# A new order of the steps of a turn: finer steps for the statistics of x and of the keys, value products in two steps

### What is the reference?

```python
# layer 0: cross attention, 16 heads of 16, ada_ln is a LayerNorm scaled and shifted by silu(cond) @ Wss
xq, xkv = ada_ln(x, cond, Wss_q), ada_ln(ctx, cond, Wss_kv)
q = xq @ Wq + bq;  k, v = split(xkv @ Wkv + bkv)
x = x + softmax(q k^T / 4) v @ Wp + bp
# layer 1: attention to the raw context, then three experts and a gate
nx = layer_norm(x) * gamma + beta
evidence = softmax(nx Wq (ctx Wk)^T / 16) (ctx Wv)
combined = [nx, evidence, cond]
router = softmax(combined @ router_W + router_b)
h = silu(combined @ e_w1 + e_b1)                      # 3 experts x 512
routed = sum_e router_e * (h_e @ e_w2 + e_b2)
g = sigmoid(silu(combined @ gate_w1 + gate_b1) @ gate_w2 + gate_b2)
out = x + g * (routed @ out_w + out_b)
```

### What was edited?

Nothing of the computation is changed; the order of the steps on each engine is.

- The statistics of x and of the keys become separate steps: `aggr` 0 and 1 on VectorE, `power` 0 and 1 on GpSimd. The normalisation of six tiles, before in steps of three and three, is six steps, two in each of slots 2, 3 and 4. The transposes `tr1` (x) come in slot 3 and `trc` (keys) in slot 4; before, both came in slot 5.
- The modulation of keys is split in two steps, each beside one of x in slots 5 and 6; its conversion to the high part is a step of its own (`c_hi`) in slot 7, and the low part (`mod_c_lo`) comes after the hidden step of unit 8, just ahead of the key product.
- Of the router, only the first step stays in slot 7; the rest (`route` 1) moves behind unit 9.
- Each value product is cut into the products with the values (`pvn`) and those with ones (`pvd`), with steps between. The key scores and hidden units of the second half have a hand-made order.
- `ctr` and `ct_hi` move ahead of the softmax's maximum, `ct_lo` between maximum and exponentials.
- x of the pair after the next is loaded at the turn's end, in place of the next pair's at its start.
- Two waits on TensorE are narrowed to the part that is needed.

```diff
         ROW_SLOTS = 8
-        FIRST = [("power", 0), ("norm", 0), ("norm", 1), "split_ab", "trc", "tr1", "mod_c", "mod_c_lo", ("mod_x", 0), ("mod_x", 1), "x_hi", "x_lo",
-                 "kv", "kv_hi", "kv_lo", ("q", 0), ("q", 1), ("q_ev", 0), ("q_ev", 1), "q_hi", "q_lo", "stk", "stq", "split_n", "res", "ctr", "ct_hi", "ct_lo",
-                 "g", "g_hi", "g_lo"]
+        FIRST = [("power", 0), ("power", 1), *[("norm", t) for t in range(TT + 2)], "split_ab", "tr1", "trc", ("mod_c", 0), ("mod_c", 1), "c_hi", "mod_c_lo",
+                 ("mod_x", 0), ("mod_x", 1), "x_hi", "x_lo", "kv", "kv_hi", "kv_lo", ("q", 0), ("q", 1), ("q_ev", 0), ("q_ev", 1),
+                 "q_hi", "q_lo", "stk", "stq", "split_n", "res", "ctr", "ct_hi", "ct_lo", "g", "g_hi", "g_lo", ("load", 0, 1)]
 
         def turn_order(back, ahead):
             order = []
@@ -241,59 +241,79 @@
                 if (back or at >= 0) and (ahead or at <= 0):
                     order.extend((s, 0, at) if isinstance(s, str) else (*s, at) for s in steps)
 
-
-            add("load", at=1)
-            between = {0: [("stats", 0)], 1: [("stats", 1)], 2: [("stats", 2), "power"], 6: ["mod_c_lo", ("mod_x", 0)], 7: [("mod_x", 1)]}
-            behind = {3: [("norm", 0)], 4: [("norm", 1)], 5: ["trc", "tr1", "mod_c"], 7: ["x_hi", "x_lo"]}
-            add(("hid", 0), at=-1)
+            def hidden_unit(*steps):
+                add(*steps, at=-1)
+
+            def score(*units):
+                for u in units:
+                    add(("st", u), ("ex", u))
+
+
+            between = {0: [("stats", 0)], 1: [("stats", 1), ("aggr", 0), ("power", 0)], 2: [("stats", 2), ("aggr", 1), ("power", 1)],
+                       8: ["mod_c_lo"]}
+            behind = {2: [("norm", 0), ("norm", 1)], 3: [("norm", 2), ("norm", 3), "tr1"], 4: [("norm", 4), ("norm", 5), "trc"],
+                      5: [("mod_x", 0), ("mod_c", 0)], 6: [("mod_x", 1), ("mod_c", 1)], 7: ["x_hi", "x_lo", "c_hi"]}
+            hidden_unit(("hid", 0))
             for m in range(ROW_SLOTS):
                 units = range(m * MXU // ROW_SLOTS, (m + 1) * MXU // ROW_SLOTS)
-                add(("hid", m + 1), ("th", m), ("si", m), at=-1)
+                hidden_unit(("hid", m + 1), ("th", m), ("si", m))
                 add(*between.get(m, ()), at=1)
                 if m == 7:
-                    add("route", at=-1)
+                    add(("route", 0), at=-1)
                 add(*[("mxs", u) for u in units], *[("mxr", u) for u in units])
-                add(("hh", m), ("hl", m), at=-1)
+                hidden_unit(("hh", m), ("hl", m))
                 add(*behind.get(m, ()), at=1)
 
-            first = ROW_SLOTS + 1
-            scores = [[] for _ in range(HC)]
-            for u in range(STU):
-                scores[first + u * (HC - first) // STU].append([("st", u), ("ex", u)])
-            add(("hid", first), ("th", ROW_SLOTS), ("si", ROW_SLOTS), at=-1)
+
+            hidden_unit(("hid", 9), ("th", 8), ("si", 8))
+            add(*between[8], at=1)
             add("mt", "mt_hi")
             add("kv", "kv_hi", "kv_lo", at=1)
-            add(("hh", ROW_SLOTS), ("hl", ROW_SLOTS), at=-1)
+            hidden_unit(("hh", 8), ("hl", 8))
             add(("q", 0), at=1)
-            for m in range(first, HC):
-                cuts = {first: (0, 2), first + 1: (0, 1)}.get(m, (1, 2))
-                before, between, after = scores[m][:cuts[0]], scores[m][cuts[0]:cuts[1]], scores[m][cuts[1]:]
-                add(*[s for unit in before for s in unit])
-                if m > first:
-                    add(("hid", m), at=-1)
-                add(("th", m), at=-1)
-                add(*[s for unit in between for s in unit])
-                add(("si", m), at=-1)
-                if m == first:
-                    add(("q", 1), ("q_ev", 0), ("q_ev", 1), at=1)
-                if m == first + 1:
-                    add("q_hi", "q_lo", at=1)
-                if m > HC - 3:
-                    add(("pv", m - (HC - 3)))
-                add(*[s for unit in after for s in unit])
-                add(("hh", m), ("hl", m), at=-1)
-                if m == first + 1:
-                    add("keep", at=-1)
-                if m == HC - 4:
-                    add(("pv", 0))
-                if HC - 3 <= m < HC - 1:
-                    add(("nrm", m - (HC - 3)))
+            score(0, 1)
+            hidden_unit(("th", 9))
+            add(("q", 1), ("q_ev", 0), at=1)
+            hidden_unit(("si", 9))
+            add(("q_ev", 1), at=1)
+            score(2, 3)
+            hidden_unit(("hh", 9), ("hl", 9), ("route", 1), ("hid", 10))
+            score(4, 5)
+            hidden_unit(("th", 10))
+            add("q_hi", "q_lo", at=1)
+            add(("pvn", 0))
+            hidden_unit(("si", 10))
+            score(6)
+            add(("pvd", 0))
+            hidden_unit(("hh", 10), ("hl", 10), ("hid", 11))
+            add(("nrm", 0))
+            score(7, 8)
+            hidden_unit(("th", 11), ("si", 11), ("hid", 12))
+            score(9)
+            add(("pvn", 1))
+            hidden_unit(("hh", 11), ("hl", 11))
+            score(10)
+            add(("pvd", 1))
+            hidden_unit(("th", 12))
+            score(11)
+            hidden_unit(("si", 12), ("hid", 13))
+            add(("nrm", 1))
+            hidden_unit(("hh", 12), ("hl", 12), "keep")
+            score(12)
+            add(("pvn", 2))
+            score(13)
+            add(("pvd", 2))
+            hidden_unit(("th", 13))
+            score(14)
+            hidden_unit(("si", 13))
+            score(15)
+            hidden_unit(("hh", 13), ("hl", 13))
 
             vw = [[("vw", u), ("vw_hi", u), ("vw_lo", u)] for u in range(VWU)]
             add("cond")
             split = [[("ao_hi", g), ("ao_lo", g)] for g in range(4)]
-            add(*split[0], *vw[0], *split[1], ("nrm", 2), *vw[1], ("pv", 3), ("nrm", 3), *vw[2], ("wp", 0), *split[2], *split[3],
-                ("x1", 0), ("ln2s", 0))
+            add(*split[0], *vw[0], *split[1], ("nrm", 2), *vw[1], ("pvn", 3), ("pvd", 3), ("nrm", 3), *vw[2], ("wp", 0),
+                *split[2], *split[3], ("x1", 0), ("ln2s", 0))
             add(("l2", 0), at=-1)
             add(*vw[3], ("wp", 1), ("x1", 1), ("ln2s", 1), *vw[4], *vw[5], "ln2x", *vw[6], *vw[7], "tr2")
             add("stk", "stq", at=1)
@@ -301,9 +321,11 @@
             add(("base", 0), ("gate", 0), ("out", 0), ("l2", 1), at=-1)
             add("nx_hi", "nx_lo", "sc2")
             add(("base", 1), ("gate", 1), ("out", 1), at=-1)
-            add("max2", "exp2")
+            add("ctr", "ct_hi", at=1)
+            add("max2")
+            add("ct_lo", at=1)
+            add("exp2")
             add("res", at=1)
-            add("ctr", "ct_hi", "ct_lo", at=1)
             add("w2")
             add(("l2", 2), ("base", 2), at=-1)
             add("g", at=1)
@@ -313,6 +335,7 @@
             add("g_hi", "g_lo", at=1)
             add("rt")
             add(("base", 3), ("gate", 3), ("out", 3), at=-1)
+            add("load", at=2)
             return order
 ...
             def power1(j, u):
-                due(pool, d_mv, j, TT + 2, TT + 2)
 ...
+                tiles = slice(0, TT) if u == 0 else slice(TT, TT + 2)
+                due(pool, d_mv, j, TT + 2, tiles.stop)
 ...
                 due(act, g_xres, j - 1, 1, 1)
+                due(act, d_st, j - 1, TT + 2, TT + 2)
 ...
             def normalise(j, u):
-                due(act, g_nm, j, 1, 1)
+                due(act, g_nm, j, 2, 1 if u < TT else 2)
                 due(act, pe_trc, j - 1, 1, 1)
                 due(act, pe_tr1, j - 1, KD, KD)
                 due(act, pe_tr2, j - 2, KD, KD)
-                for t in range(TT - 1) if u == 0 else [TT - 1]:
-                    act.activation(xn[:, t, :], xin[:, t, :], ACT.Identity, scale=rstd[:, t:t + 1], bias=shift[:, t:t + 1])\
+                if u < TT:
+                    act.activation(xn[:, u, :], xin[:, u, :], ACT.Identity, scale=rstd[:, u:u + 1], bias=shift[:, u:u + 1])\
                        .then_inc(a_xn, 1)
-                for b in range(2) if u == 1 else []:
-                    act.activation(cn[0:NK, b, :], cin[0:NK, b, :], ACT.Identity, scale=rstd[0:NK, TT + b:TT + b + 1],
-                                   bias=shift[0:NK, TT + b:TT + b + 1]).then_inc(a_xn, 1)
+                else:
+                    act.activation(cn[0:NK, u - TT, :], cin[0:NK, u - TT, :], ACT.Identity, scale=rstd[0:NK, u:u + 1],
+                                   bias=shift[0:NK, u:u + 1]).then_inc(a_xn, 1)
 ...
-            def modulate_c(j, u):
+            def modulate_c(j, k):
                 due(act, pe_trc, j, 1, 1)
+                due(act, d_par, j, 1, 1)
                 due(act, d_kl, j - 1, 1, 1)
 ...
+                for b in range(2):
+                    lo = b * NK
+                    act.activation(kv32[:, k, lo:lo + NK], O[:, k * K2 + lo:k * K2 + lo + NK], ACT.Identity,
```

(85 more changed lines are left out.)

### What did one profiled run look like?

One profiled execution on the slowest core, in us unless ns is written; L12 is line 12 of the kernel. 1 busy time (PEld: TensorE's weight loads), 2 busy tenths in 40 slices (PEclk: granted clock), 3 DMA queues, 4 the chain that ended last, 5 costly groups with the idle time before them and its releaser, 6 DMA issues.

```text
span 1613.4 us, 30483 instructions
## 1 busy us (share of the span) xinstructions
PE 1449.4 (90%) x11642; PEld 1006.2 (62%) x11642; DVE 1052.0 (65%) x2147; ACT 812.6 (50%) x1656; POOL 442.3 (27%) x426
## 2 busy tenths in 40 slices
PE   5848799999999999899999999998999999999997
PEld 3525557575666657576666757576675757566565
DVE  4445557576675857677676757676675757667464
ACT  1325463746455473745556373645547374554442
POOL 1010232324132332423132231414233242313132
PEclk9858899999999999999999999999999999999998
DMA  8120102011110102011110201111010201110000
GB/s 254 56 48 11 42 9 59 4 30 36 30 34 12 55 7 53 12 31 37 23 40 10 57 4 31 36 30 33 14 53 8 59 4 30 36 25 19 5 15 14
DMA packets 70066, 55.16 MB, mean 34 GB/s; under 512 B 27456, under 2 KB 66688, under 8 KB 69920
## 3 DMA queue, kind: packets, MB, share of 16 engines
q1 hardware_dynamic: 52640, 38.81, 9.4%
q10 hardware_dynamic: 17280, 14.40, 3.2%
HBM read 23.84 MB, written 8.62 MB: 20 GB/s over the span
## 4 chain that ended last, share of the span: by engine, by line
issue 31%; PE 30%; DVE 17%; ACT 11%; POOL 5%; DMA 4%; SPq 0%; ACTq 0%; POOLq 0%; DVEq 0%
PE H L1033 8%; PE S L1033 5%; DVE h L999 4%; DVE mx L893 4%; DMA xin<-in_x 4%; PE M L1033 3%; PE O L1033 3%; PE S L1185 3%; DVE acc L1015 2%; POOL hs L514 2%; ACT xn L591 2%; PE O L1202 2%; PE DN L1202 2%; POOL x1k L519 2%; PE DN L1033 2%
## 5 line engine op out<-in xcount | busy, mean ns | idle before, releaser
L514 POOL TENSOR_TENSOR hs<-h,hs 128x512 f16<-128x512 f32 x224 | 258.4, 1156 | 475.5 <-ACT hs L722 475.5
L1033 PE MATMUL H<-nx,w_n 128*128 128x512 f16 x1344 | 328.4, 380 | 31.2 <-DVE h L999 31.0
L999 DVE SCALAR_TENSOR_TENSOR h<-h,H 128x512 f32<-128x512 f32 x224 | 153.1, 683 | 208.7 <-ACT h L716 208.5
L1033 PEld LDWEIGHTS H<-nx,w_n 128*128 128x128 f16 x1344 | 124.2, 98 | 156.6 <-DVE h L999 46.0
L722 ACT ACTIVATE hs<-h 128x512 f16<-128x512 f32 x224 | 140.8, 629 | 133.1 <-DVE h L999 133.1
L1033 PE MATMUL H<-wt,vw 121*128 121x256 f16 x1344 | 183.8, 272 | 0.0
L662 ACT ACTIVATE probs<-S 120x512 f32<-120x512 f32 x256 | 145.7, 598 | 58.6 <-PE S L1185 58.4
L1033 PEld LDWEIGHTS H<-wt,vw 121*128 121x128 f16 x1344 | 130.8, 97 | 64.1
L716 ACT ACTIVATE h<-H 128x512 f32<-128x512 f32 x224 | 131.1, 585 | 69.4 <-PE H L1033 69.4
L1033 PE MATMUL S<-w_ev,ct 128*120 128x512 f16 (+1 forms) x768 | 160.6, 355 | 1.8
L893 DVE TENSOR_REDUCE mx<-S 128x4 f32<-128x480 f32 x256 | 154.8, 646 | 11.2 <-PE S L1163 10.8
(11 more groups left out here) (256 smaller groups left out, 2163.3 us busy)
## 6 DMA issues: line engine op xcount, KB each, us to landing
qst<-feat SPq DMA_DIRECT2D x192, 64.0 KB, 2.0
xin<-in_x ACTq DMA_DIRECT2D x16, 512.0 KB, 4.3
out<-x1k SPq DMA_DIRECT2D x16, 512.0 KB, 2.9
kst<-kvx SPq DMA_DIRECT2D x384, 15.0 KB, 1.8
cin<-in_ctx ACTq DMA_DIRECT2D x16, 240.0 KB, 4.8
probs<-in_L_xcond_e_w SPq DMA_DIRECT2D x6, 512.0 KB, 8.8
hs<-in_L_xcond_e_w SPq DMA_DIRECT2D x4, 512.0 KB, 10.5
qst<-mth SPq DMA_DIRECT2D x16, 128.0 KB, 3.0
```

The source lines that it names most:

```text
L514: nc.gpsimd.tensor_tensor(hs[:, 1, m, :], h32[:, m % 2, :], hs[:, 0, m, :], ALU.subtract).then_inc(g_hl, 1)
L999: nc.vector.scalar_tensor_tensor(h32[:, m % 2, :], h32[:, m % 2, :], 1.0, HB[m % 2][:, :], ALU.add, ALU.mult)\
L1033: mm = nc.tensor.matmul(bank, lhsT, rhs, start=first and n == 0, stop=last and n == len(pairs) - 1)
```

### What were the times without the change?

| what | value |
|---|---|
| time, median of 3 runs | 1616.98 us (1614.32 to 1617.54) |
| the profiled execution, time and span | 1615.25 us, 1613.4 us |
| granted TensorE clock, mean | 0.973 |
| TensorE matmuls busy | 1449.4 us (90%) |
| VectorE busy | 1052.0 us (65%) |
| ScalarE busy | 812.6 us (50%) |
| GpSimd busy | 442.3 us (27%) |
| DMA, mean rate | 34 GB/s |
| chain that ended last | issue 31%, TensorE 30%, VectorE 17%, ScalarE 11%, GpSimd 5%, DMA 4% |
| first step of the statistics on GpSimd (`vtmp`, 16 times) | starts 65.0 to 1386.6 us, so a turn is 88.1 us |

### What was expected?

TensorE was taken to bound the middle turns, busy 1449.4 of 1613.4 us; 0.8 + 0.4 + 0.9 + 1.1 - 1.3 = 1.9 us a turn, 28 us over 15 turns, shaded to 22: 1595 us, 8 in 10 within 1568 to 1622 us.

### Did it help?

The kernel now needs 1.5% more time.

The changed kernel takes 1639.42 us (median of 4 runs, 1635.74 to 1647.8) against 1616.88 us before: slower, ratio 1.015 with a 95% interval of 1.0106 to 1.0193. The profiled execution took 1642.11 us, with a span of 1640.3 us.

The account below looks back on a forecast made before the run.

Parts of the forecast that it names:

- only one new wait: At the key product: waiting for the modulated keys' low half, now behind the hidden step; start some 1.0 to 1.5 us later.
- two normalisations a slot: Row-score slots: spreads ScalarE's blocks of three or four; with keys and x scaled side by side, 0.6 to 1.0 us a turn.
- The low half of the keys: Key product: low half, 0.65 us, now follows the hidden step; counted as 1.3 us a turn against the gains.
- The finer slots: Row-score slots: spread ScalarE work and router steps leaving the last slot, put at 0.8 + 0.4 us a turn.
- Smoother work on ScalarE: Row-score slots: two normalisations a slot, keys and x scaled side by side; 0.6 to 1.0 us a turn, 0.8 in the sum.
- the router out of the last slot: Last row-score slot: router steps leaving it help a little, 0.4 us a turn.
- the largest wait of the kernel before, 1.02 us: Row-score slots: TensorE waits up to 1.02 us after ScalarE's block of three or four normalisations ahead of a tanh.
- The rest of the turn: Outside the row-score slots: ct wait removed, 0.9 us, and most of the exponentials' wait, 1.1 us a turn.
- the earlier context keys: Ahead of the softmax: keys transposed and split there take away the ct wait, 0.9 us a turn.
- the interleaved scores and value halves: Second half: value products halved between exponentials, hidden products earlier; 1.1 of the exponentials' 1.5 us a turn.
- how the kernel could end at 1627 us: Three full slots: ScalarE limits, key product waits 2.5 us or more a turn, exponentials gain nothing; slower overall had chance 0.17.
- the waits that it saw: TensorE, middle turns: waits for hidden-unit step, exponentials and low half of ct, 4.4 us a turn over 4.2 turns.

### Why was the prediction wrong?

The forecast was 1595 us, a gain of 22 us; the kernel became 22.5 us slower. The main cause of that is two stalls of TensorE of 1.9 us a turn each in the row-score slots. With the transposes put one slot later and the low half of the keys one slot earlier, the same kernel took 1591.98 us instead of 1639.42 us. (The two were measured apart, beside 1613.52 and 1616.88 us for the kernel before: 21.5 us faster than before the one, 22.5 us slower the other.) The step of the prediction that failed is its statement that only one new wait, that of the key product for the low half of the keys, stands against the gains.

- **The transposes of x: the step that was missing.** The prediction counted two normalisations a slot as pure relief. It did not ask where the transposes that read them went. The change moved them from slot 5 to slot 3, right behind the normalisation of tiles 2 and 3 (1.07 us on ScalarE), and TensorE waited 1.88 us a turn, 29.0 us in all. With the transposes of x and of the keys moved one slot later and nothing else, the kernel took 1618.08 us, 21.3 us less.
- **The low half of the keys: right mechanism, a little small.** The forecast was that the key product would start 1.0 to 1.5 us later, 1.3 us in the sum. TensorE waited 1.93 us in each turn, of which some returned elsewhere; moving the conversion of the keys and their low half back by a slot took off 24.4 us, 1.6 us in each of 15 turns, drops of the clock included. What made it larger: in its new position the step ran beside GpSimd's 2.12 us subtraction for x and took 1.27 us, not the 0.65 us that it took in the kernel before and that the sum used.
- **The clock: not in the prediction.** It took the granted clock of the middle turns, 1.00, for given. In the changed kernel it fell to half eight times between 200 and 1400 us, each time behind one of the two stalls, and a turn with one drop took 94.88 us against 92.88 us. With the stall of the transposes alone, a turn took 91.4 us without a drop and 93.2 us with one; with neither stall the turns took 90.0 to 90.8 us. So that stall cost about 1.0 us of a turn, less than its 1.88 us, as other waits shrank, and a drop cost 1.9 us more. The Trainium skill, "TensorE: Matmul & The Clock Gate", Part 1, says that the gate follows how busy the engine has been of late; the traces agree, with eight drops when both stalls are there, six or four with one of them, and none between 200 and 1400 us with neither.
- **The finer slots: a gain that did not come.** Smoother work on ScalarE and the router out of the last slot were put at 0.8 + 0.4 us a turn. With both stalls mended, the finer slots took 1591.98 us; the old slots with the same rest took 1589.68 us. So this term is nothing, or slightly against the change: the waits for the hidden step in the mended kernel are 39.2 us, with the old slots 33.9 us. Behind the normalisations the relief did come: TensorE waited 0.23 us there, and 0.96 us with the old slots. But where keys and x are scaled it waited 0.60 and 1.56 us, and 1.02 us with the old slots. The prediction had read the largest wait of the kernel before, 1.02 us, as one behind the block of normalisations; it stood behind the scaling and conversion of the keys (2.1 us on ScalarE), and behind the normalisations it was 0.80 us. A part of the 1.56 us comes from the mending, which puts the conversion of the keys ahead of that slot's tanh: in the changed kernel it was 0.93 us. Whether finer slots with the conversion elsewhere would win was not run and stays open.
- **The rest of the turn: right, a little large.** For the earlier context keys and the interleaved scores and value halves the sum had 0.9 + 1.1 = 2.0 us a turn. With the old slots and this new rest the kernel took 23.8 us less than before, 1.6 us a turn; how it divides between the two was not measured. TensorE's wait for the exponentials had been 24.2 us, that for ct 24.6 us of which 8.2 us at the start; what is left is 1.2 us at the scores, 7.5 us that moved to the first product behind the scores, and 9.6 us for ct.

Together, for a turn: the rest -1.6 us, finer slots +0.2 us (2.3 us over 15 turns), keys' low half +1.6 us, transposes +1.4 us, drops included, which makes +1.6 us; 22.5 us over 15 turns are 1.5 us. Taken from the ratios to the kernel before, the last two terms are 1.5 and 1.2 us, and 3.1 us for both edits together, so each is known to some tenths of a microsecond only. The prediction also told how the kernel could end at 1627 us: ScalarE as the limit of the slots, a wait of 2.5 us or more a turn for the keys, and no gain at the exponentials. The wait for the keys was smaller, 1.93 us, and the exponentials did gain; the transposes and the clock, which made the kernel slower still, were not in it. The prediction's turn of 88.1 us is a mean with two short first turns, and full turns took 91.3 to 92.7 us; this moves the waits that it saw from 4.4 to 4.6 us a turn, and its result hardly.

### What carries over to other kernels?

When an order of steps is changed on engines that work in order, look first at each step of the bounding engine that has moved up, and ask whether its last input is made in the same slot: the step waits, and so does ready work queued behind it. Give a product that depends on another engine one slot of distance to its producer; here one slot was worth 18 to 24 us at each of two places. A stall of 1.9 us on TensorE lengthened a turn by about 1.0 us here, and a fall of the clock behind it by another 1.9 us, so a kernel at a granted clock of 1.00 has more to lose than its waits show.

### What did the runs show of the hardware that was not expected?

- Idle stretches of TensorE of only 1.9 us were followed by a granted clock of half in some turns and not in others, with the same instructions around them: 8 drops in 13 turns with two stalls a turn, 4 or 6 with one. Within one kernel the runs spread accordingly, 1635.74 us at a mean granted clock of 0.968 to 1647.8 us at 0.963, against 1590.64 to 1594.36 us with both stalls gone.
- A VectorE subtraction with two inputs in SBUF took 1.27 us instead of 0.65 us where it overlapped a subtraction of GpSimd by 0.76 us, and 2.19 us where it overlapped it by 1.68 us. This is the line of the changed kernel, durations in ns as least, median and largest of 16, and then that of the kernel with the step one slot earlier, which meets no such neighbour:

```profile
L886 DVE TENSOR_TENSOR kvx<-kv,kvx x16: 658/1272/2190, 78.6 to 1431.9; 128x480 f16<-128x480 f32 x16
```

```profile
L885 DVE TENSOR_TENSOR kvx<-kv,kvx x16: 651/651/659, 78.2 to 1403.2; 128x480 f16<-128x480 f32 x16
```

  The Trainium skill, "GPSIMD Engine Reference", Specifications, states that GpSimd's SBUF interfaces are shared with VectorE and that instructions of VectorE with two SBUF inputs contend; the trace agrees, and GpSimd's own step kept its time (median 2122 ns, 2127 ns before), so that VectorE alone paid.
